# A vision layer on one core: projection and attention matrices merged, biases added on three engines

### What is the reference?

```python
encoded = flat + pos_emb                       # pixels of a patch plus its position
h = restored @ dense_w + dense_b               # 256 pixels -> 256 features
h = concatenate([cls_tok, h])                  # 1025 tokens per image
X = layernorm(h)
Q = rope(X @ W_Q); K = rope(X @ W_K); V = X @ W_V
h = h + (einsum(Q, K) * decay_mask) @ V        # causal, decays by 0.96875 per token
h = h + moe(layernorm(h))                      # router, best 2 of 8 experts
```

### What does the change do?

The embedding is linear, so keys, queries and values can be made straight from the pixels, by the product of the projection matrix (its mean over features taken out) and each weight matrix. This product is formed once in the prologue. Positions are added to the pixels by VectorE, so the embedding has no positions of its own to add any more, only the bias. The bias's share of the values enters as one more product for each of four tiles, a matrix of ones against the bias rows; its share of keys and queries is added in PSUM by ScalarE ahead of the rotation. The embedding itself is still projected (for the norm and the residual), but is no longer transposed and split. The pixels' halves get two buffers each.

```diff
 (tensor, functions of a turn)
-            def transpose_a(i, j):
-
-                wait(pe, h1_done, 2 * both(i, j, -2))
-                pe.wait_ge(h0_done, 2 * own(i, j))
-                for k in range(KC):
-                    for c in range(TILES):
-                        mm = pe.transpose(pair[3][:, k, c * P:(c + 1) * P], h0[:, j, c, k * P:(k + 1) * P],
-                                          ident_sb[:, :])
-                    mm.then_inc(at_mm, 1)
...
-                x = (lambda k: a_hi[:, k, :]), (lambda k: a_lo[:, k, :])
+                x = (lambda k: x_hi[j][:, k, :]), (lambda k: x_lo[j][:, k, :])
...
-                    x = [lambda k, half=half: half[:, k, c * P:(c + 1) * P] for half in (a_hi, a_lo)]
+                    x = [lambda k, half=half: half[:, k, c * P:(c + 1) * P] for half in (x_hi[j], x_lo[j])]
                     w = [lambda k, half=half: value(half)[:, k, :] for half in (qkv_hi, qkv_lo)]
-                    mm = split_product(own_bank(pair[2], pair[3], c), x, w, True)
+                    dst = own_bank(pair[2], pair[3], c)
+                    pe.matmul(dst, ones_row[:, :], bias_pair[:, :], start=True, stop=False)
+                    mm = split_product(dst, x, w, True, begin=False)
...
 (tensor, turn)
                     scores(i, j)
-                if lives(i, j, 1):
-                    transpose_a(image(i, j, 1), parity(j, 1))
                 if lives(i, j, 0):
                     state_steps(i, j)
 (tensor, prologue)
+            def merge(dst, weight):
+                for k in range(KC):
+                    for j in range(KC):
+                        mm = pe.matmul(dst(k), dense_t[:, j, k * P:(k + 1) * P], weight(j), start=(j == 0),
+                                       stop=(j == KC - 1))
+                mm.then_inc(merged_mm, 1)
+            merge(lambda k: pair[1][:, k, :], lambda j: query_key(qkv_sb)[:, :, j, :])
...
+            merge(lambda k: pair[3][:, k, 0:DX], lambda j: value(qkv_sb)[:, j, :])
...
-            position(0, (pair[1], pair[2]))
...
-            position(1, (pair[0], pair[2]))
 (scalar)
-            def split_a(i, j):
-
-                wait(act, q_mm, 2 * own(i, j, -1))
-                copy_banks(lambda m: a_hi[:, m, :], pair[3], at_mm, 2 * both(i, j, -1), a_hi_done)
+            def add_bias(i, j, m):
+
+                src, mm = ((pair[1], k_mm), (pair[0], q_mm))[m]
+                for f in range(KC):
+                    act.wait_ge(mm, 2 * own(i, j, -1) + f + 1)
+                    act.activation(src[:, f, :], src[:, f, :], ACT.Identity, bias=qk_bias[:, 1 - m, f:f + 1])\
+                        .then_inc(biased, 1)
...
                 if lives(i, j, 0):
+                    add_bias(i, j, 0)
                     copy_v(i, j)
+                    add_bias(i, j, 1)
...
-                if lives(i, j, 1):
-                    split_a(image(i, j, 1), parity(j, 1))
 (vector)
-            def add_position(i, j):
+            def take_h0(i, j):
 
                 wait(dve, h1_done, 2 * both(i, j, -2))
                 for m, buf in enumerate((pair[0], pair[2])):
                     dve.wait_ge(h0_mm, 2 * own(i, j, -1) + m + 1)
-                    at = j * TILES + 2 * m
-                    dve.tensor_tensor(h0[:, j, 2 * m:2 * m + 2, :], buf[:, :, 0:DX], posw[:, at:at + 2, :], ALU.add)\
-                        .then_inc(h0_done, 1)
+                    dve.tensor_tensor(h0[:, j, 2 * m:2 * m + 2, :], buf[:, :, 0:DX],
+                                      bias_sb[:, :].unsqueeze(1).to_broadcast([P, 2, DX]), ALU.add).then_inc(h0_done, 1)
+
+            def add_position(i, j):
+
+                dve.wait_ge(x_loaded, 16 * own(i, j))
+                dve.tensor_tensor(x_sb[:, :, :], x_sb[:, :, :], pos_sb[:, :, j * W:(j + 1) * W], ALU.add)\
+                    .then_inc(x_summed, 1)
...
-            def low_a(i, j):
-
-                wait(dve, q_mm, 2 * own(i, j, -1))
-                for m in range(2):
-                    dve.wait_ge(a_hi_done, 2 * both(i, j, -1) + m + 1)
-                    dve.tensor_tensor(a_lo[:, m, :], pair[3][:, m, :], a_hi[:, m, :].bitcast(F32), ALU.subtract)\
-                        .then_inc(a_lo_done, 1)
...
-                src, mm, tables = ((pair[1], k_mm, 2), (pair[0], q_mm, 0))[m]
+                src, tables = ((pair[1], 2), (pair[0], 0))[m]
                 wait(dve, rope_done, 2 * own(i, j, -1) - 1 + m)
-                dve.wait_ge(mm, 2 * own(i, j))
+                dve.wait_ge(biased, 4 * own(i, j, -1) + 2 + 2 * m)
...
                     rotate(i, j, 1)
                     take_key_scale(i, j)
+                if lives(i, j, 2):
+                    add_position(image(i, j, 2), j)
...
                     after_retention(image(i, j, -1), parity(j, -1))
                 if lives(i, j, 1):
-                    add_position(image(i, j, 1), parity(j, 1))
+                    take_h0(image(i, j, 1), parity(j, 1))
...
-                if lives(i, j, 1):
-                    low_a(image(i, j, 1), parity(j, 1))
```

More of the change, by code:

```diff
@@ L161, in phase1 @@
         x_sb = sb("x_sb", [P, KC, W])
-        x_hi = sb("pixels_hi", [P, KC, W], F32R)
-        x_lo = sb("pixels_lo", [P, KC, W], F32R)
+        x_hi, x_lo = [None, None], [None, None]
+        x_hi[0] = sb("pixels_hi0", [P, KC, W], F32R)
+        x_lo[0] = sb("pixels_lo0", [P, KC, W], F32R)
         dense_hi = sb("dense_hi", [P, KC, DX], F32R)
         dense_lo = sb("dense_lo", [P, KC, DX], F32R)
-        posw = sb("posw", [P, S // P, DX])
+        pos_sb = sb("pos_sb", [P, KC, S])
+        sb("pixels_end", [P, 64])
         qkv_hi = sb("qkv_hi", [P, QKV], F32R)
         qkv_lo = sb("qkv_lo", [P, QKV], F32R)
-        a_hi = sb("a_hi", [P, KC, W], F32R)
-        a_lo = sb("a_lo", [P, KC, W], F32R)
+        x_hi[1] = sb("pixels_hi1", [P, KC, W], F32R)
+        x_lo[1] = sb("pixels_lo1", [P, KC, W], F32R)
         rope_sb = sb("rope_sb", [P, 4, NJ, W])
@@ L214, in phase1 @@
         before_states = z_sb[:, 1:, :, :].rearrange("p c k n -> p (c k n)")
-        pos_sb = before_states[:, 0:KC * S].rearrange("p (k s) -> p k s", k=KC)
-        qkv_sb = before_states[:, KC * S:KC * S + QKV]
+        qkv_sb = before_states[:, 0:QKV]
         def query_key(buf):
@@ L268, in phase1 @@
         s0 = sb("s0", [P, 1])
+        dense_c, bias_c = by_cos[:, 0, :, D:2 * D], by_cos[:, 1, :, D:D + P]
+        a0_t = by_sin[:, 1, 1, 0:D].rearrange("p (k n) -> p k n", k=KC)
+        sums = sb("sums", [P, KC + 1])
+        qk_bias = sb("qk_bias", [P, 2, KC])
+        bias_hi = sb("bias_hi", [P, DX], F32R)
+        bias_pair = sb("bias_pair", [P, DX], F32R)
+        ones_row = sb("ones_row", [P, P], F32R)
         early_loaded, loaded = sem("early_loaded"), sem("loaded")
@@ L274, in phase1 @@
         half_set = sem("half_set")
-        mean_set, mean_mm, centred = sem("mean_set"), sem("mean_mm"), sem("centred")
+        mean_set, sums_done, centred = sem("mean_set"), sem("sums_done"), sem("centred")
+        x_summed, merged_mm, ones_set = sem("x_summed"), sem("merged_mm"), sem("ones_set")
+        bias_mm, bias_split, biased = sem("bias_mm"), sem("bias_split"), sem("biased")
         qkv_split = sem("qkv_split")
@@ L288, in phase1 @@
         cls_normed, normed = sem("cls_normed"), sem("normed")
-        at_mm, a_hi_done, a_lo_done = sem("at_mm"), sem("a_hi_done"), sem("a_lo_done")
+        at_mm, cls_turned = sem("at_mm"), sem("cls_turned")
         q_mm, k_mm, v_mm = sem("q_mm"), sem("k_mm"), sem("v_mm")
@@ L454, in tensor, with split_product @@
         def tensor(pe, experts):
-            def split_product(dst, x, w, x_stationary, low_ready=None):
+            def split_product(dst, x, w, x_stationary, begin=True):
                 passes = [(k, 0, b) for k in range(KC) for b in (1, 0)] + [(k, 1, 0) for k in range(KC)]
                 for n, (k, a, b) in enumerate(passes):
-                    if a == 1 and k == 0 and low_ready:
-                        low_ready()
                     lhs, rhs = (x[a](k), w[b](k)) if x_stationary else (w[b](k), x[a](k))
-                    mm = pe.matmul(dst, lhs, rhs, start=(n == 0), stop=(n == len(passes) - 1))
+                    mm = pe.matmul(dst, lhs, rhs, start=(begin and n == 0), stop=(n == len(passes) - 1))
                 return mm
@@ L489, in project @@
                 for c in range(TILES):
-                    x = [lambda k, half=half: half[:, k, c * P:(c + 1) * P] for half in (x_hi, x_lo)]
+                    x = [lambda k, half=half: half[:, k, c * P:(c + 1) * P] for half in (x_hi[j], x_lo[j])]
                     w = [lambda k, half=half: half[:, k, :] for half in (dense_hi, dense_lo)]
@@ L522, in features @@
                          for half in (qkv_hi, qkv_lo)]
-                    low_ready = (lambda: pe.wait_ge(a_lo_done, 2 * both(i, j))) if m == 1 and f == 0 else None
-                    split_product(dst[:, f, :], x, w, False, low_ready).then_inc(done, 1)
+                    split_product(dst[:, f, :], x, w, False).then_inc(done, 1)
```

(189 more changed lines are left out.)

10 lines of the change are left out of this document (removed).

### Where does the old version spend its time?

One profiled execution on the slowest core, in us unless ns is written; L12 is line 12 of the kernel. 1 busy time (PEld: TensorE's weight loads), 2 busy tenths in 40 slices (PEclk: granted clock), 3 DMA queues, 4 the chain that ended last, 5 costly groups with the idle time before them and its releaser, 6 DMA issues. The chain is left out here.

```text
span 1381.2 us, 33034 instructions
## 1 busy us (share of the span) xinstructions
PE 1295.1 (94%) x8946; PEld 1188.9 (86%) x8947; DVE 1184.9 (86%) x3453; ACT 641.1 (46%) x1275; POOL 806.0 (58%) x811
## 2 busy tenths in 40 slices
PE   7799999999999999999999996889999989999995
PEld 6688888888888888888888886889999989999994
DVE  3589999998999989989999898988888878888885
ACT  2122323213223232132231325768877778888882
POOL 1235666656656667566665664655555546665565
PEclk9899999999999999999999999999999999999998
DMA  8501221211212112112121125889999878778872
GB/s 299 180 32 48 73 71 55 88 47 64 79 47 80 63 60 83 47 72 71 52 87 52 63 78 193 282 292 324 334 322 320 297 242 253 249 236 245 246 242 97
DMA packets 84857, 209.34 MB, mean 152 GB/s; under 512 B 15872, under 2 KB 25376, under 8 KB 84256
## 3 DMA queue, kind: packets, MB, share of 16 engines
q1 hardware_dynamic: 58624, 135.20, 31.0%
q0 software_dynamic: 26176, 73.47, 14.1%
HBM read 97.42 MB, written 84.90 MB: 132 GB/s over the span
## 5 line engine op out<-in xcount | busy, mean ns | idle before, releaser
L1407 POOL DMA_INDIRECT records<-rec,place_of x256 | 267.3, 1044 | 130.0 <-issue 67.9
L1646 PE MATMUL pair<-x_hi,w_sb 128*128 128x256 f32 x1152 | 227.7, 290 | 9.3 <-DMA w_sb<-every 8.4
L1667 PE MATMUL pair<-every,g_hi 128*128 x1152 | 223.3, 287 | 9.0 <-DVE raw L1796 6.0
L785 ACT ACTIVATE kt_sb<-pair,key_scale 128x256 f32<-128x256 f32 x128 | 50.1, 474 | 377.0 <-PE pair L551 377.0
L1839 POOL DMA_INDIRECT partial<-raw,row_of x144 | 142.3, 988 | 110.0 <-DVE raw L1796 74.2
L1646 PEld LDWEIGHTS pair<-x_hi,w_sb 128*128 128x128 f32 x1152 | 186.9, 194 | 12.1 <-DMA w_sb<-every 5.4
L1839 POOL DMA_INDIRECT out<-raw,row_of x144 | 144.2, 1002 | 90.2 <-DVE raw L1796 46.0
L1667 PEld LDWEIGHTS pair<-every,g_hi 128*128 128x128 f32 x1152 | 186.9, 194 | 11.2 <-issue 11.0
L1667 PE MATMUL pair<-every,g_lo 128*128 x576 | 164.4, 285 | 0.0
L1646 PE MATMUL pair<-x_lo,w_sb 128*128 128x256 f32 x576 | 164.2, 285 | 0.0
L1709 ACT ACTIVATE pair<-pair,b_sb 128x256 f32<-128x256 f32 x288 | 118.7, 448 | 60.8 <-PE pair L1646 38.4
(11 more groups left out here) (205 smaller groups left out, 3262.6 us busy)
## 6 DMA issues: line engine op xcount, KB each, us to landing
x_in<-records SPq DMA_DIRECT2D x144, 272.0 KB
w_sb<-every SPq DMA_DIRECT2D x72, 512.0 KB
raw<-partial SPq DMA_DIRECT2D x72, 256.0 KB
x_sb<-x_fm SPq DMA_DIRECT2D x32, 512.0 KB, 3.6
records<-rec,place_of POOLq DMA_INDIRECT x258, 2.4
raw<-w SPq DMA_DIRECT2D x16, 256.0 KB, 5.0
records<-pads SPq DMA_DIRECT2D x2, 1904.0 KB
records<-pads SPq DMA_DIRECT2D x14, 272.0 KB
```

The source lines that it names most:

```text
L1407: pool.indirect_dma_start(records, bass.IndirectOffsetOnAxis(ap=place_of[:, j, n, c:c + 1], axis=0), rec[:, j, c, :], None).then_inc(scatt ...
L1646: mm = pe.matmul(hidden(j)[:, f, rows], w[:, h, k, f * P:(f + 1) * P], x[:, o, k, rows], start=(n == 0), stop=(n == 3 * KC - 1))
L1667: mm = pe.matmul(dst, x[:, o, k, c * P:(c + 1) * P], w, start=(n == 0), stop=(n == 3 * KC - 1))
```

### What were the times without the change?

| what | before |
|---|---|
| median of three runs | 1385.38 us (1381.33 to 1390.58) |
| profiled execution, its own time | 1383.03 us |
| its span | 1381.2 us |
| TensorE busy over the span | 94% |
| VectorE busy over the span | 86% |
| ScalarE busy over the span | 46% |
| GpSimd busy over the span | 58% |
| 300 to 500 us: TensorE, VectorE, ScalarE, GpSimd busy | 193.66, 182.72, 55.16, 127.53 us |
| granted TensorE clock, 300 to 500 us | 1.00 |

### What was expected?

Two loops of nearly equal length, TensorE's and VectorE's, were taken to set the turn. About 12 us from the turns and 2 us from the prologue took 1385.4 us to about 1371 us, range 1356 to 1387.

### Did it help?

The edit cost 2.3% of the run time.

The changed kernel takes 1418.76 us (median of four runs, 1414.74 to 1419.6) against 1386.18 us before, a ratio of 1.023 with a 95% interval from 1.019 to 1.027: slower by 32.6 us. The profiled execution has a span of 1417.6 us, 36.4 us more than before.

What follows compares the result with a forecast made beforehand.

Steps and rivals of the forecast that it cites:

- ScalarE's part: Token stage: ScalarE's bias adds put about 0.7 us between keys and rotation, mostly hidden.
- the gain: Token stage: net 0.4 us saved in each of some 31 turns, about 12 us.
- less product work: TensorE, each turn: transposes save some 0.9 us, bias products cost 0.5 us; product work hardly shrinks.
- a shorter wait of TensorE: Ahead of the projection in each turn: most of TensorE's 0.92 us wait for VectorE's query rotation goes.
- VectorE's work about equal: VectorE, each turn: drops two subtractions of 682 ns, gains one addition priced at 1226 ns.
- The addition's price: VectorE's position addition over 1024 elements costs the same as the 1226 ns subtraction of that shape.
- the wait of the state products: TensorE ahead of the state products: 0.7 us of the gap filled by the removed transposes reopens.
- The delay of the key transposes: Addition ahead of the embedding's read delays the key transposes some 0.2 us once the loops settle.
- The way to a slower kernel: Addition delays the embedding's read by 1.2 us, ScalarE's step lies bare: 0.5 us lost per turn; chance of slower 0.10.
- A gain of 2 us: Prologue: the low-half wait goes, partly paid for by merging the matrices; 2 us gained.
- the 4.27 us wait: Prologue: the 4.27 us wait for the low half of the embedding goes.

### Why the change is slower, and where the prediction failed

**Main cause.** The change puts the bias addition to the queries ahead of the router's exponentials in ScalarE's program, so these small instructions now come behind the query products: in the turn shown below they start at 417.55 us, as the last bias addition (416.96 us, 0.66 us long) ends. VectorE waits for them in turn, and the queries' rotation and the next projection stand behind VectorE. In the traces the wait is 15.9 us in eight turns, 2.0 us in each, and with the exponentials taken ahead of the query biases the kernel took 1387.18 us instead of 1418.76. Yet that order is only half of the cause: with ScalarE's order left as changed and the position addition moved to a later place in VectorE's program, the kernel took 1388.73 us. It needs both to lose the time in the turns. (A further 4.1 us are lost once, in the first turn; see the prologue below.)

**How the two work together.** The stretch from the start of the keys' rotation to the end of the queries' rotation on VectorE shows it. The timeline of the kernel before (start, duration, engine):

```profile
421.88 1.22 DVE L924 TENSOR_TENSOR by_cos<-pair,rope_sb 128x1024 f32<-128x1024 f32 x1
...
425.10 0.23 ACT L803 ACTIVATE expo<-below 128x32 f32<-128x32 f32 x1 [1.38 <-DVE below L1015]
...
425.51 1.25 POOL L1397 TENSOR_TENSOR k_sb<-by_cos,by_sin 128x512 f32<-128x512 f32 x1
425.65 1.22 DVE L1022 TENSOR_TENSOR chosen<-idx 128x4 f32<-128x4 uint32 x2
426.74 1.27 POOL L1398 TENSOR_TENSOR k_sb<-by_cos,by_sin 128x512 f32<-128x512 f32 x1
426.90 1.19 DVE L1025 TENSOR_TENSOR hit<-iota_sb,chosen 128x64 f32<-128x64 f32 x1
428.12 0.20 DVE L1032 CAST taken<-hit 128x64 bf16<-128x64 f32 x1
```

GpSimd's two key rotations begin 3.63 us after VectorE's keys (425.51 less 421.88), and two tiny VectorE steps that fall on them last until they end: 1.22 and 1.19 us, where they take 0.25 and 0.22 us in the kernel after. The Trainium skill, "SBUF — State Buffer", section "Who interferes with whom", says that a VectorE instruction with two SBUF inputs contends with a GpSimd instruction that reads SBUF, that the port pair they share is an exclusive lock, and that issue order decides who blocks; these rows agree: the rotations begin first, and the two steps, each with two inputs in SBUF, last until they end. VectorE reaches `taken`, which needs the exponentials, 6.24 us after it began with the keys.

The same stretch after the change:

```profile
411.79 1.22 DVE L922 TENSOR_TENSOR by_cos<-pair,rope_sb 128x1024 f32<-128x1024 f32 x1
...
416.63 1.26 POOL L1389 TENSOR_TENSOR k_sb<-by_cos,by_sin 128x512 f32<-128x512 f32 x1
...
416.96 0.66 ACT L759 ACTIVATE pair<-pair,qk_bias 128x512 f32<-128x512 f32 x1 [0.74 <-PE pair L470]
417.55 0.22 ACT L794 ACTIVATE expo<-below 128x32 f32<-128x32 f32 x1
...
417.86 1.26 POOL L1390 TENSOR_TENSOR k_sb<-by_cos,by_sin 128x512 f32<-128x512 f32 x1
417.96 1.21 DVE L1030 CAST taken<-hit 128x64 bf16<-128x64 f32 x1 [1.89 <-ACT expo L794]
...
421.52 1.21 DVE L922 TENSOR_TENSOR by_sin<-pair,rope_sb 128x1024 f32<-128x1024 f32 x1
```

The addition stands ahead of the steps that release GpSimd's scatter, so the key rotations, which follow the scatter, come at 4.84 us, 1.21 us later. VectorE is past its small steps by then, stands at the wait from 4.28 us on, and the exponentials end only at 5.98 us. The first rotation of the keys runs beside an idle VectorE, and the second still holds the cast for 1.21 us, though the cast has one input only. The stretch takes 10.94 us against 9.99 us: 1.89 us of waiting and one hold of about 1.0 us, against two holds of 0.97 us each. Both leave 8.05 us of VectorE's own, so the stretch is 0.95 us longer, and the whole loss of a turn, 0.92 us (25.91 against 24.99 us), is in this place.

The same stretch with the addition late and the exponentials still behind the query biases:

```profile
396.55 1.22 DVE L922 TENSOR_TENSOR by_cos<-pair,rope_sb 128x1024 f32<-128x1024 f32 x1
...
400.18 1.27 POOL L1389 TENSOR_TENSOR k_sb<-by_cos,by_sin 128x512 f32<-128x512 f32 x1
400.33 1.22 DVE L1020 TENSOR_TENSOR chosen<-idx 128x4 f32<-128x4 uint32 x2
...
400.85 0.66 ACT L759 ACTIVATE pair<-pair,qk_bias 128x512 f32<-128x512 f32 x1 [0.74 <-PE pair L470]
401.42 1.27 POOL L1390 TENSOR_TENSOR k_sb<-by_cos,by_sin 128x512 f32<-128x512 f32 x1
401.44 0.22 ACT L794 ACTIVATE expo<-below 128x32 f32<-128x32 f32 x1
...
401.58 1.18 DVE L1023 TENSOR_TENSOR hit<-iota_sb,chosen 128x64 f32<-128x64 f32 x1
402.80 0.19 DVE L1030 CAST taken<-hit 128x64 bf16<-128x64 f32 x1
```

The key rotations are back at 3.63 us and hold two steps; the exponentials end at 5.11 us, still later than VectorE would need them without the holds, but they come while it is held. With the exponentials ahead and the addition in its first place, the holds fall on two later steps instead, and nothing waits:

```profile
425.47 1.22 DVE L925 TENSOR_TENSOR by_cos<-pair,rope_sb 128x1024 f32<-128x1024 f32 x1
...
428.69 0.23 ACT L794 ACTIVATE expo<-below 128x32 f32<-128x32 f32 x1
...
429.79 0.20 DVE L1033 CAST taken<-hit 128x64 bf16<-128x64 f32 x1
...
430.31 1.26 POOL L1392 TENSOR_TENSOR k_sb<-by_cos,by_sin 128x512 f32<-128x512 f32 x1
430.41 1.19 DVE L1039 TENSOR_TENSOR psum<-parts 128x4 f32<-128x4 f32 x1
```

Single turns show the same without the addition. Once between 300 and 500 us GpSimd's scatter pauses for 2.2 us, and the key rotations of the next turn come late. In the kernel before, with ScalarE's copies over keys and queries added and no position addition, the exponentials are late in every turn (they end about 4.7 us after VectorE began with the keys). Seven turns have the key rotations at 3.63 us and a stretch of 10.0 us; in the eighth they come at 4.84 us, VectorE waits, and the stretch takes 10.86 us:

```profile
477.61 1.22 DVE L933 TENSOR_TENSOR by_cos<-pair,rope_sb 128x1024 f32<-128x1024 f32 x1
...
482.13 0.22 ACT L810 ACTIVATE expo<-below 128x32 f32<-128x32 f32 x1
482.45 1.26 POOL L1406 TENSOR_TENSOR k_sb<-by_cos,by_sin 128x512 f32<-128x512 f32 x1
482.55 1.22 DVE L1041 CAST taken<-hit 128x64 bf16<-128x64 f32 x1 [0.65 <-ACT expo L810]
```

The kernel before itself has such a turn too, with the rotations at 4.84 us but with exponentials that end at 3.44 us. Nothing waits, and its stretch is 9.90 us:

```profile
471.86 1.22 DVE L924 TENSOR_TENSOR by_cos<-pair,rope_sb 128x1024 f32<-128x1024 f32 x1
...
475.07 0.23 ACT L803 ACTIVATE expo<-below 128x32 f32<-128x32 f32 x1 [1.37 <-DVE below L1015]
476.18 0.19 DVE L1032 CAST taken<-hit 128x64 bf16<-128x64 f32 x1
...
476.70 1.26 POOL L1397 TENSOR_TENSOR k_sb<-by_cos,by_sin 128x512 f32<-128x512 f32 x1
```

So late exponentials cost time where the key rotations come late as well, and neither does alone. These are single turns; no run removed the holds by themselves.

**The step that failed: ScalarE's part.** The prediction priced the bias additions as 0.7 us between products and rotation, mostly hidden. That is their length on the path of keys and queries, and as such it was nearly right: the same passes in the kernel before, with copies (582 ns each) in place of biases (662 ns), made it slower by a ratio of 1.0043 only, 0.05 us in a turn and 5.2 us at the start. What it did not ask is what stands behind them in ScalarE's order. The exponentials take no input from the queries. Before, they ended 3.45 us after VectorE began with the keys; the change puts them behind the last query product, and they end at 5.98 us.

**The step that failed: the gain.** The prediction took 0.4 us off each turn, from less product work and a shorter wait of TensorE, with VectorE's work about equal. Its own count of VectorE speaks against that: where VectorE's work is equal and VectorE sets the turn, there is nothing to gain. With the exponentials taken ahead of the query biases and the addition moved late as well, the turn took 24.93 us against 24.99 before, and the kernel 1383.75 us, a ratio of 0.999 with an interval across 1; VectorE was busy 182.5 of 200 us, against 182.7 before, and TensorE's wait ahead of the projection, most of which was to go, was still 0.44 us (3.1 us in seven turns) against 0.79 us (6.3 us in eight). With the position addition then left out (and so the positions with it), the turn fell to 24.28 us and the time to 1366.99 us, while TensorE did the same products. So VectorE had set the turn. TensorE, then busy 195.6 of 200 us, seems to set it 0.65 us lower; no run tests that.

**What was right.** The addition's price (1226 ns forecast, 1219 measured) and the wait of the state products that comes back once the transposes are gone (0.7 us forecast, 0.55 measured) were close. The delay of the key transposes by the late read of the embedding was foreseen, but at 0.2 us, and measured 0.36 us; with the addition late it is gone. The way to a slower kernel that the prediction named, half a microsecond lost in each turn from the addition and from ScalarE's step, gave about 1400 us. It has the two parties right, but not how they meet, and under half of the loss.

**The prologue.** A gain of 2 us was forecast, and the 4.27 us wait did go. But in the first turn VectorE waited 5.98 us at the position addition for pixels whose load is issued behind sixteen loads of weights, and the first rank product came 4.1 us later. With the addition late in the turn it came at 61.52 us, as before (61.60 us), so that loss hangs on the addition's place, and the forecast gain does not show there either.

### What carries over to other kernels?

When work is put into an engine's program, look at what stands behind it there: a short instruction with nothing to do with the new work inherits its wait, and whoever needs that short instruction inherits it too. Count the work of each engine that runs close to the limit before a gain on one of them is booked; here a saving on TensorE was worth nothing while VectorE's turn was as long as before. And if moving one instruction brings back a loss, try the other suspect as well before naming a cause: here each of two moves brought back nearly all of it.

### What was not expected of the hardware?

GpSimd's first rotation of the queries takes 1291 ns on average before and 2279 ns after, where VectorE's position addition (two inputs in SBUF) starts 0.1 us ahead of it: it ends 1.16 us after the addition does, so it seems to run only once the addition is over. With the addition in the later place it takes 1292 ns again. Small VectorE steps of about 0.2 us last about 1.2 us when they fall on GpSimd's rotations, until these end. A hold of this kind can cover another wait: it did so in the kernel with the addition late, which took 1388.73 us with the exponentials as late as the change puts them in ScalarE's program.
